# Small probability blocks turned behind the big maxima, moved by their own DMAs, with the rope orders shifted

## The diff under test

VectorE takes the big maxima first in a step; the small turns of the step before and the pair swap come after them, then the small maxima, then the big turns. In a group's first step the small maxima come after the big turns. Big and small squares have semaphores of their own, and separate DMAs: the big squares of a step go in that step, the small ones in the next. ScalarE keeps the high half of rope at the end of its step, not ahead of the small exponentials; GpSimd keeps the low half one step later, between the next cosine product and its sine product. TensorE makes the small scores of a group's first step after the projection.

```diff
@@ -48,6 +47,11 @@
 C_IDB, C_TRIQ, C_TRI0, C_BF = 0, 128, 256, 384
 
 
+def small_folds(b, g, s):
+
+    return 2 * ((STEPS_P - 1) * ((b * HKV + g) * PAIRS + s // STEPS_P) + s % STEPS_P)
+
+
 def rope_index(b, g, k):
 
     return b * ROPES_B + g * ROPES_G + k
@@ -80,9 +84,15 @@
     return 2 * (small_w - 1) + h * (big_w - 1) if big else h * (small_w - 1)
 
 
-def fold_landed(b, g, s):
-
-    return 16 * QUADS * ((b * HKV + g) * (STEPS_G // 2) + s // 2 + 1)
+def fold_moves(s):
+
+    return QUADS if s % STEPS_P == 0 else 2 * QUADS
+
+
+def fold_landed(b, g, s, before=0):
+
+    per_group, so_far = (sum(fold_moves(u) for u in range(s % 2, end, 2)) for end in (STEPS_G, s + 1 - before))
+    return 16 * ((b * HKV + g) * per_group + so_far)
 
 
 def half_of(k):
@@ -336,15 +346,23 @@
                 move(kk[1][:], kk[0][:]).then_inc(k_copied, 16)
                 move(kl[1][:], kl[0][:]).then_inc(k_copied, 16)
 
-            def move_folds(b, g, s):
+            def move_folds(b, g, s, big):
 
                 dst = probsT[:, s % 2, :].rearrange("p (a x) -> p a x", a=QUADS)
                 src = folded[s % 2].rearrange("p (c x) -> p c x", c=QUADS)
-                sp.wait_ge(fold_done, FOLDS * step_index(b, g, s) + FOLDS)
-                sp.sem_inc(spacer, 1)
-                sp.wait_ge(pv_done, step_index(b, g, s) + 1)
+                border = QUAD * dve_slot(s % STEPS_P, 1, 0)
+                first, end = (border, QUAD * BY_DVE) if big else (0, border)
+                if first == end:
+                    return
+                if big:
+                    sp.wait_ge(big_folded, 2 * step_index(b, g, s) + 2)
+                    sp.sem_inc(spacer, 1)
+                    sp.wait_ge(pv_done, step_index(b, g, s) + 1)
+                else:
+                    sp.wait_ge(small_folded, small_folds(b, g, s))
                 for a in range(QUADS):
-                    sp.dma_start(dst[:, a, BY_PE * QUAD:], src[QUAD * a:QUAD * a + QUAD, :, :]).then_inc(fold_in[s % 2], 16)
+                    sp.dma_start(dst[:, a, BY_PE * QUAD + first:BY_PE * QUAD + end], src[QUAD * a:QUAD * a + QUAD, :, first:end]
+                                 ).then_inc(fold_in[s % 2], 16)
 
             def load_values(b, g, p):
 
@@ -378,6 +396,7 @@
                     load_slabs(b, g + 1)
                 if s == 5 and not last:
                     load_values(b, g + 1, 0)
+                move_folds(b, g, s, 1)
                 if last and b == 0:
                     for dst, src in loads[EARLY_LOADS + 2 * s - 4:EARLY_LOADS + 2 * s - 2]:
                         sp.dma_start(dst, src).then_inc(ffn_w_in, 16)
@@ -394,7 +413,7 @@
             move(slab_b[:], w_qk[:, :, 0, 256:384]).then_inc(slab_b_in, 16)
             for b in range(B):
                 batch(b)
-            move_folds(B - 1, HKV - 1, STEPS_G - 1)
+            move_folds(B - 1, HKV - 1, STEPS_G - 1, 0)
 
             def spread_weights(n):
 
@@ -545,7 +564,8 @@
 
                 sigma = step_index(b, g, s)
                 score_rows(b, g, s, 1)
-                score_rows(b, g, s, 0)
+                if s:
+                    score_rows(b, g, s, 0)
                 first = isinstance(g, int) and g == 0
                 if first and s == 1:
                     pe.wait_ge(v_kept, 4 * b + 4)
@@ -572,6 +592,8 @@
                     pe.wait_ge(x_split, 2 * b + 4 if b + 1 < B else 1)
                 for ahead, k in rope_plan(b, s, 0, last):
                     project(b, g + ahead, k, proj_bank)
+                if s == 0:
+                    score_rows(b, g, s, 0)
                 if first and s == 0:
                     if b:
                         pe.wait_ge(o_kept, sigma + 1)
@@ -773,7 +795,10 @@
                 sigma = step_index(b, g, s)
                 width = widths(n)[big] * 128
                 if big and depth > 1:
-                    act.wait_ge(fold_done, FOLDS * sigma - FOLDS)
+                    act.wait_ge(big_folded, 2 * sigma - 2)
+                    g2, s2 = earlier(g, s, 2)
+                    if s2 % STEPS_P:
+                        act.wait_ge(small_folded, small_folds(b, g2, s2))
                     act.wait_ge(turn_full, sigma + 1)
                 for h in range(2):
                     item, q = (0 if big else 2) + h, block_at(n, big, h)
@@ -809,6 +834,7 @@
                 if b < B:
                     A(xT[:, 0, a * HALF:a * HALF + HALF], src[:, :], ACT.Copy).then_inc(x_high, 1)
                 else:
+                    act.wait_ge(rope_sum, ROPES_B * B + ROPES_G)
                     A(x2T[a], src[:, :], ACT.Copy).then_inc(x2_kept, 1)
 
             def keep_out(b, a, src):
@@ -835,8 +861,6 @@
                     inverse_deviations(2 * b + 1, TILES, 2 * TILES)
                 if depth > 0:
                     keep_turned(b, *earlier(g, s, 1))
-                for ahead, k in rope_plan(b, s, 1, last):
-                    keep_high(b, g + ahead, k)
                 exponentials(b, g, s, 0, depth)
                 shared = (first and s < 2) or (last and s == 2)
                 if depth > 1 and shared:
@@ -859,6 +883,8 @@
                     keep_outputs(b, *earlier(g, s, 2))
                 if first and s == 0:
                     keep_values(b)
+                for ahead, k in rope_plan(b, s, 1, last):
+                    keep_high(b, g + ahead, k)
 
             wr = w_raw[:, 0:HKV * 384].rearrange("p (g n) -> p g n", g=HKV)
             wk = io["wk"].rearrange("p (g d) -> p g d", g=HKV)
@@ -1039,6 +1065,13 @@
                 out_t, inv_t = (o_raw[:, n * 256:n * 256 + 256].rearrange("p (a t) -> p a t", a=2) for n in range(2))
                 P.tensor_tensor(dst, out_t, inv_t, ALU.mult).then_inc(o_scaled, 1)
 
+            def low_plan(b, g, s, last):
+
+                plan = [(g + ahead, k) for ahead, k in rope_plan(b, s, 2, last)]
+                if s == 0 and not (b == 0 and isinstance(g, int) and g == 0):
+                    plan.append((g, PROJ_A - 1))
+                return plan
+
             def step(b, g, s, last, depth):
 
                 for ahead, k in rope_plan(b, s, 1, last):
@@ -1047,14 +1080,16 @@
                     pool.wait_ge(raw_kept, r + 1)
                     P.tensor_tensor(roped[:, c, :], raw[:, c, :], cf[:, C_COS + half_of(k) * HALF:C_COS + half_of(k) * HALF + HALF],
                                     ALU.mult).then_inc(cos_done, 1)
+                for g0, k in low_plan(b, g, s, last):
+                    keep_low(b, g0, k)
+                for ahead, k in rope_plan(b, s, 1, last):
+                    r, c = rope_index(b, g + ahead, k), k % 2
                     sin_product(b, g + ahead, k)
                     pool.wait_ge(cos_done, r + 1)
                     pool.wait_ge(sin_done, r + 1)
                     P.tensor_tensor(roped[:, c, :], roped[:, c, :], turned[:, c, :], ALU.add).then_inc(rope_sum, 1)
                 if depth > 0:
                     spread_sums(b, *earlier(g, s, 1))
-                for ahead, k in rope_plan(b, s, 1, last):
-                    keep_low(b, g + ahead, k)
                 if depth > 1:
                     scale_outputs(b, *earlier(g, s, 2))
                 if last and b == B - 1 and s >= 3:
@@ -1179,14 +1214,19 @@
                 dve.sem_inc(spacer, 1)
                 V.stream_shuffle(turned[:, c, :], raw[:, c, :], SWAP).then_inc(swapped, 1)
 
-            def row_maxima(b, g, s):
-
-                small_w, big_w = widths(s % STEPS_P)
+            def big_maxima(b, g, s):
+
+                big_w = widths(s % STEPS_P)[1]
                 sigma = step_index(b, g, s)
                 for h in range(2):
                     dve.wait_ge(rows_full, 4 * sigma + h + 1)
                     V.tensor_reduce(neg_max[:, s % 2, h:h + 1], rows[h][:, 0:big_w * 128], AX_X, ALU.max, negate=True
                                     ).then_inc(max_ready, 1)
+
+            def small_maxima(b, g, s):
+
+                small_w = widths(s % STEPS_P)[0]
+                sigma = step_index(b, g, s)
                 dve.wait_ge(rows_full, 4 * sigma + 4)
                 V.tensor_reduce(neg_max[:, s % 2, 2:4], small[:, :, 0:small_w * 128], AX_X, ALU.max, negate=True
                                 ).then_inc(max_ready, 1)
@@ -1197,43 +1237,46 @@
                 dve.wait_ge(sum_spread, step_index(b, g, s) + 1)
                 V.reciprocal(inv_sum[:, s % 2, :], exp_sum[:, s % 2, :]).then_inc(sum_inverted, 1)
 
-            def fold(s, big, h):
+            def fold(s, big, h, done):
 
                 n = s % STEPS_P
                 at, first, end = dve_slot(n, big, h), block_at(n, big, h) + 1, block_at(n, big, h) + widths(n)[big]
                 dst = folded[s % 2].rearrange("p (c k i) -> p k c i", c=QUADS, i=QUAD)[:, at:at + end - first, :, :]
                 src = probs[s % 2][:, first * 128:end * 128].rearrange("p (k c i) -> p k c i", c=QUADS, i=QUAD)
-                V.transpose(dst, src).then_inc(fold_done, 1)
+                V.transpose(dst, src).then_inc(done, 1)
```

(22 more changed lines are left out.)

## What the kernel has to compute

```python
def attention(x):                       # x: layernormed, (4, 1024, 128)
    q, k, v = x @ Wq, x @ Wk, x @ Wv    # 16, 4 and 4 heads of 64
    q, k = rope(q), rope(k)             # pairs (even, odd) turned by position
    scores = einsum("bkgqd,bkpd->bkgqp", q_grouped, k) / 8
    scores = where(causal, scores, -1e30)
    return (softmax(scores) @ v) @ Wo
x = x + layernorm(attention(layernorm(x)))
x = x + layernorm(ffn(layernorm(x)))    # linear, swiglu, 4 of 8 experts and a shared one, linear, swiglu
```

## The kernel as it stood

| | |
|---|---|
| median of 3 runs | 1301.33 us (1299.72 to 1304.39) |
| profiled execution, its time | 1299.49 us |
| profiled execution, its span | 1297.7 us |
| mean granted TensorE clock | 0.975 |
| busy: TensorE | 1112.7 us (86%) |
| busy: VectorE | 939.2 us (72%) |
| busy: ScalarE | 780.1 us (60%) |
| busy: GpSimd | 672.1 us (52%) |
| DMA queue 1, share of 16 engines | 54.6% |
| moves `probsT<-work` | 512 of 224 KB, 4.1 us to landing |

### Its profile

How to read it: one execution, slowest core, us unless ns; L and a number is a source line. 1 busy time by engine, 2 the same in 40 slices (tenths; PEclk the granted TensorE clock), 3 DMA queues, 4 the chain that set the end, 5 groups by cost and what they waited for, 6 DMA issues and landing times.

```text
span 1297.7 us, 27056 instructions
## 1 busy us (share of the span) xinstructions
PE 1112.7 (86%) x8712; PEld 773.0 (60%) x8712; DVE 939.2 (72%) x1862; ACT 780.1 (60%) x1741; POOL 672.1 (52%) x716
## 2 busy tenths in 40 slices
PE   3789888989888888898898879898887889999996
PEld 2556565676566555765565558565655756566563
DVE  7978777757777779477777884777769176666655
ACT  3677676746776766376777663777766334444444
POOL 1467675725675656275766652766763133333332
PEclk8999999999999998999999999999999999999999
DMA  5667678754767665457686563686765131111120
GB/s 170 154 139 195 166 159 202 166 144 99 181 145 188 141 172 126 107 129 190 137 196 165 134 160 72 136 195 163 172 164 118 48 130 66 74 74 74 74 74 25
DMA packets 138813, 175.94 MB, mean 136 GB/s; under 512 B 45296, under 2 KB 133488, under 8 KB 137584
## 3 DMA queue, kind: packets, MB, share of 16 engines
q1 hardware_dynamic: 137536, 174.57, 54.6%
q10 hardware_dynamic: 1200, 0.39, 0.1%
HBM read 24.06 MB, written 2.23 MB: 20 GB/s over the span
## 4 chain that ended last, share of the span: by engine, by line
PE 30%; ACT 17%; issue 16%; POOL 16%; DVE 16%; DMA 2%; SPq 1%; ACTq 1%; POOLq 1%; DVEq 0%
ACT work L781 9%; POOL roped L1053 5%; DVE neg_max L1188 5%; POOL roped L1048 4%; POOL turned L1008 4%; PE rows L495 4%; DVE work L1206 3%; PE o_out L690 3%; PE o_out L540 3%; PE rows L437 2%; PE o_out L454 2%; PE proj_bank L454 2%; PE rows L438 2%; PE rows L439 2%; ACT o_raw L797 2%
## 5 line engine op out<-in xcount | busy, mean ns | idle before, releaser
L781 ACT ACTIVATE work<-rows,neg_max 128x1024 f32<-128x1024 f32 (+3 forms) x256 | 242.6, 951 | 233.9 <-DVE neg_max L1188 231.9
L1206 DVE STREAM_TRANSPOSE work<-work 128x896 f32<-128x896 f32 (+6 forms) x448 | 289.1, 684 | 0.0
L540 PE MATMUL o_out<-probsT,v_g 128*64 128x128 f32 (+1 forms) x3328 | 279.7, 318 | 7.4 <-DMA probsT<-work 6.8
L1188 DVE TENSOR_REDUCE neg_max<-rows 128x1 f32<-128x1024 f32 (+3 forms) x256 | 248.0, 1010 | 16.0 <-PE rows L498 15.7
L540 PEld LDWEIGHTS o_out<-probsT,v_g 128*64 128x64 f32 x3328 | 203.0, 137 | 75.8 <-issue 28.9
L1040 POOL TENSOR_TENSOR attnT<-o_raw 128x256 f32 (+1 forms) x128 | 93.8, 733 | 129.3 <-ACT o_raw L797 127.5
L495 PE MATMUL rows<-kk,qh 64*128 64x512 f32 (+2 forms) x512 | 108.3, 418 | 34.0 <-ACT probsT L790 23.9
L1048 POOL TENSOR_TENSOR roped<-raw,cf 128x512 f32<-128x512 f32 x92 | 100.5, 1093 | 65.1 <-ACT raw L750 65.1
L781 ACT ACTIVATE work<-small,neg_max 128x128 f32<-128x128 f32 (+3 forms) x256 | 131.5, 522 | 0.1
L1198 DVE RECIPROCAL inv_sum<-exp_sum 128x4 f32<-128x4 f32 x128 | 22.5, 176 | 140.8 <-ACT work L781 140.8
L1053 POOL TENSOR_TENSOR roped<-roped,turned 128x512 f32<-128x512 f32 x92 | 117.4, 1276 | 13.3
(11 more groups left out here) (193 smaller groups left out, 2302.2 us busy)
## 6 DMA issues: line engine op xcount, KB each, us to landing
probsT<-work SPq DMA_DIRECT2D x512, 224.0 KB, 4.1
kk<-kk SPq DMA_DIRECT2D x16, 512.0 KB, 4.6
kl<-kl SPq DMA_DIRECT2D x16, 512.0 KB, 5.6
v_g<-v_all SPq DMA_DIRECT2D x32, 256.0 KB, 4.1
probsT<-scratch SPq DMA_DIRECT2D x4, 2048.0 KB, 7.1
attnT<-scratch SPq DMA_DIRECT2D x4, 2048.0 KB, 6.8
slab_a<-w_qk SPq DMA_DIRECT2D x15, 256.0 KB, 4.2
xm<-in_x SPq DMA_DIRECT2D x4, 512.0 KB, 8.7
```

The costliest lines, as they stand in the source:

```text
L540: ins = mm(dst.rearrange("p (k c i) -> p k c i", c=QUADS, i=QUAD), v_g[p][:, t, :], x, start=t == 0, stop=t == big_w - 1)
L781: A(probs[s % 2][:, q * 128:q * 128 + width], (rows if big else turn_bank)[h][:, 0:width], ACT.Exp, bias=neg_max[:, s % 2, item:item + 1], ...
L1188: V.tensor_reduce(neg_max[:, s % 2, h:h + 1], rows[h][:, 0:big_w * 128], AX_X, ALU.max, negate=True).then_inc(max_ready, 1)
L1206: V.transpose(dst, src).then_inc(fold_done, 1)
```

## On the chip

Run time went down by 3.3%.

| | before | after |
|---|---|---|
| median | 1300.53 us (4 runs) | 1257.91 us (1256.51 to 1259.86, 4 runs) |
| ratio, 95% interval | | 0.9669 (0.9643 to 0.9695) |
| span of the profiled execution | 1297.7 us | 1258.0 us |
| mean granted TensorE clock | 0.975 | 0.969 |
| busy: TensorE, VectorE, ScalarE, GpSimd | 86, 72, 60, 52% | 89, 74, 63, 53% |

The account below looks back on a forecast made before the run. It took a ring of waits through VectorE, ScalarE and GpSimd to bound the attention, no engine being full. 0.4 us over 128 steps gave 51 us, less about 8 us: 1301 - 43 = 1258 us, range 1205 to 1322 us.

Parts of the forecast that it names:

- the two reasons given for it: Attention: big maxima ahead of small turns and swap; moved high-half copy and later low half. About 0.4 us a step left.
- the gain per step: Attention: 0.4 us of a step put as left from an up to 1.4 us earlier start, over 128 steps.
- most of ScalarE's wait for the big maxima could be turned into time: Attention: with turns and swap behind the big maxima, ScalarE's big exponentials could start up to 1.4 us earlier.
- The ring was forecast: Attention: small exponentials, VectorE's reciprocal, small turns, swap, big maxima, ScalarE's big exponentials, kept half behind GpSimd's sum, small exponentials.
- moving the high and the low half takes the wait for the rope sum out of the ring: Attention, ScalarE and GpSimd: moving both halves' copies takes the rope-sum wait out of the ring; no separate size given.
- The sum, 0.4 us a step times 128 less 8 us for the first steps of the groups: Attention: 51 us from 128 steps, less about 8 us, taken as 43 us off 1301 us, giving 1258 us.
- The 0.4 us: Attention: gain put as left per step after the moved work takes its new places; 51 us over 128 steps.
- the 8 us: First step of each group: about 8 us taken off because the small scores now come after the projection.
- SyncE's queue would just hold 7 issues a step where it had 4: SyncE's queue, attention: 3 more issues a step on average just fit into its 2.2 us wait for VectorE.
- 1.6 to 2.8 us had been reckoned: SyncE's queue: extra work a step from 3 more issues on average, at 0.54 to 0.94 us each.
- The way to the other side: Attention: issues and smaller packets make SyncE's queue longest, small blocks late, 0.3 us more a step, about 1340 us; slower 0.18.

## Looking back

### Why the prediction was right, and which steps of it were not

The kernel went from 1300.53 to 1257.91 us (ratio 0.9669, interval 0.9643 to 0.9695); 1258 us had been forecast. The direction and a part of the mechanism were right. That the number was met to a microsecond is luck: one of the two reasons given for it was wrong, and the gain per step was a guess.

**The main cause.** The rope orders did it: the copy of the high half moved behind the small exponentials on ScalarE, the low half a step later on GpSimd, and with it the late small scores and maxima in a group's first step. With these orders alone on the kernel before, the time was 1252.67 us where the kernel before took 1298.38 us beside it (ratio 0.9654, 0.9632 to 0.9675), the whole gain. Without them, and with all the rest of the change, it was 1383.54 us. Before, many steps were closed in a ring, a chain of waits that comes back to the same instruction one step later. In one step it took 7.20 us: ScalarE's copies `raw` and `o_raw`, GpSimd's output scaling, cosine product 1.09 us, sine product 1.06 us, sum 1.27 us, ScalarE's high half, the small exponentials, and `raw` again. GpSimd's sum stood in the chain that ended last in 57 steps of the attention, all of them in the five steps of a group that the change made shorter; after, it stood there in 2. GpSimd's share of that chain was 16% before, 1% after, and 5% with the rope orders alone. What of the gain belongs to the high half and what to the low half was not measured; the two were only run together.

**The forecast that most of ScalarE's wait for the big maxima could be turned into time, by taking these maxima ahead of the small turns and the swap: wrong.** The wait was there (1.80 us a step) and was halved (0.90 us), but a wait of 0.62 us for the small maxima came in. With VectorE's old order in the changed kernel the time was 1255.66 us (ratio 0.9637, 0.9611 to 0.9664), which overlaps that of the full change. With VectorE's new order and without the rope orders it was 1383.54 us (ratio 1.062), where with neither it was 1297.09 us. The step that failed was to take the engine with the largest wait as lying on the ring. The ring was forecast with the swap and the maxima of VectorE in it; it ran through GpSimd's output scaling and cosine product in their place. VectorE's big maxima were on the chain mainly in steps 0, 3 and 4 of a group, 40 of 47 of them; in the 80 steps that became shorter they were in 15.

**The forecast that moving the high and the low half takes the wait for the rope sum out of the ring: right.** It was given as one help among two; it was the only one. ScalarE's wait for that sum fell from 21.5 us in 690 us to 5.9 us with the rope orders alone.

**The sum, 0.4 us a step times 128 less 8 us for the first steps of the groups: right in total, by luck.** The 0.4 us was a guess between nothing and 1.4 us. Measured by the reciprocals, steps 1, 2, 5, 6 and 7 of a group gained 1.1, 0.9, 0.6, 0.7 and 0.8 us, steps 3 and 4 gained nothing, and step 0 lost 1.7 us. The late small scores of step 0 move work between steps 0 and 1: with these scores early these two steps took 7.04 and 9.85 us, with them late 8.00 and 7.52 us. Taken together they took 14.94 us before and 15.52 us after, a loss of 0.58 us a group, 9.3 us in 16 groups, close to the 8 us. But with the rope orders alone they took 16.72 us, a loss of 1.78 us a group, made good in other steps; the small loss of the full change is no property of the late scores by themselves. That the scores had to go late was shown: in their old place they waited 2.53 us for GpSimd's low half in one step, and the kernel took 1274.41 us.

**The forecast that SyncE's queue would just hold 7 issues a step where it had 4: right, and it is closer to the limit than its waits say.** The queue's waits fell from 279.7 us of 720 (39%) to 127.1 us of 690 (18%). Its issues of squares grew by 1.25 us a step, where 1.6 to 2.8 us had been reckoned. The queue is on 20% of the chain that ended last, where it was on 1%, but this has no price that can be measured: with VectorE's order put back 7 issues a step gave the ratio 0.9637 and 4 gave 0.9654, with overlapping intervals. From 240 to 930 us TensorE's wait for squares grew from 4.4 to 19.3 us, a small price beside the 42.6 us won.

**The way to the other side, small squares that land late: real, but for another reason.** It had been put down to more issues and smaller packets. What makes the small squares late is VectorE's new order, which puts the small turns behind the big maxima. In the changed kernel with the squares of a step in one move, so with fewer issues, the product waited for squares 69.0 us from 240 to 930 us, and the time was 1384.75 us. The separate moves (the big squares in their own step, the small ones in the next) had been reckoned as a cost alone; they are the price of that order. Neither is needed for the gain: the separate moves alone gave 1297.09 us (ratio 1.0002).

### What to carry to other kernels

Follow the chain of waits through one whole step and back to the same instruction before trusting the largest wait, and do it for each kind of step: a large wait beside that ring can be slack, as ScalarE's for the big maxima was here. Where a ring goes over a slow engine and back, look for an operation that stands in an engine's fixed list ahead of something that doesn't need it, and put it behind; here that took the mean of a group's last three steps from 7.46 us to 6.60 us, with these orders alone and no work removed. When a change has a second part that only makes good what a third part costs, try the first part alone.

### What the runs showed of the hardware

More and shorter packets cost the DMA engines nothing that can be seen. Queue 1 of the kernel before moved 174.57 MB in 137,536 packets in 54.6% of 16 engines' span. The same row of the kernel after, and some of its rows of the moves by size (KB each, median us to landing):

```profile
q1 hardware_dynamic: 192832, 174.60, 55.5%
...
probsT<-work SPq DMA_DIRECT2D x128, 224.0 KB, 4.4
...
probsT<-work SPq DMA_DIRECT2D x128, 128.0 KB, 2.7
probsT<-work SPq DMA_DIRECT2D x128, 96.0 KB, 2.4
```

0.546 x 16 x 1297.7 = 11,337 us of engine time before, 0.555 x 16 x 1258.0 = 11,171 us after, with 40% more packets in the same bytes. The page "DMA: Bandwidth & Descriptors" of the Trainium skill, section "Why small descriptors are slow (HBM only)", says that transfers from SBUF to SBUF do not suffer the small-descriptor penalty; these moves are of that kind, and the trace agrees.

The issue itself became shorter too: the median issue of a square's move fell from 941 ns to 604 ns. Summed over the trace, 512 issues of whole moves took 466.2 us and 896 issues of parts 626.6 us, which is 1.75 times the issues in 1.34 times the time. In the kernel before the four issues of a step grow one by one, with medians of 0.54, 0.61, 0.96 and 1.27 us.

The page "Perfetto Trace Analysis" of the Trainium skill, section "DMA Optimizations", says that splitting DMAs may let some of them start sooner. Here each step's 4 moves of squares were split into 8, and the runs agree only where the landing is on the chain of waits: with the small turns late the split was worth 1384.75 - 1257.91 = 127 us, and with them early nothing (ratio to the kernel before 0.9637 with the split, 0.9654 without).
